# Last step of a fused convolution kernel: a transpose moved ahead of x4's low part, and a copy of x4 moved behind image 0's mixed values

## The edit

In step 7 Vector no longer makes the low part of x4 of image 1; in step 8 it makes it behind the transpose of pair 6's second image. In step 8 Scalar copies all eight groups of mixed values of image 0, and then x4 of image 1; before, that copy stood between the fourth and the fifth group.

```diff
@@ Scalar, step(s, odd, batch) @@
                 if is_last(s):
-                    take_mix(p, 0, range(4))
+                    take_mix(p, 0)
                     copy_4(1)
-                    take_mix(p, 0, range(4, 8))
                     take_mix(p, 1)
                     return
@@ Vector, step(s, odd, batch) @@
                 if is_last(s):
                     turn_s1(p - 1, 1)
+                    low_4(p, 1)
                     turn_back(p - 1, 0)
                     turn_back(p - 1, 1)
                     add_up(p - 1, 0, *before)
@@ Vector, end of step @@
                 else:
                     turn_s1(p, 0)
-                low_4(s, 1)
+                if not is_before_last(s):
+                    low_4(s, 1)
```

## The program it belongs to

```python
x1 = relu(conv2d(x, w1, b1, 2, 2))
x2 = relu(conv2d(concatenate((x, x1), 1), w2, b2, 2, 2))
x3 = relu(conv2d(concatenate((x, x1, x2), 1), w3, b3, 2, 2))
x4 = relu(conv2d(concatenate((x, x1, x2, x3), 1), w4, b4, 2, 2))
fea = relu(concatenate((x, x1, x2, x3, x4), 1))
fea = einsum('ij,bcjk,lk->bcil', H, fea, H)
x = conv2d(fea, w6, b6, 1, 1) + x            # x: (16, 32, 32, 32) float32
...
out = relu(_qconv(x, w1))                    # 4 bits: scale = max|x| / 7
out = relu(_qconv(out, w2, padding=1, groups=192))
out = _qconv(out, w3) + x
```

## Baseline

| what | before |
|---|---|
| time, median of 3 runs | 380.57 us (379.85 to 380.58) |
| profiled execution | 379.91 us |
| its span | 378.1 us |
| granted clock of TensorE | 1.0 |
| PE busy | 363.6 us (96%) |
| DVE busy | 283.2 us (75%) |
| ACT busy | 234.5 us (62%) |
| PE's share of the chain that ended last | 67% |

### Its profile

One profiled execution on the slowest core, in us unless ns is written; L12 is line 12 of the kernel. 1 busy time (PEld: TensorE's weight loads), 2 busy tenths in 40 slices (PEclk: granted clock), 3 DMA queues, 4 the chain that ended last, 5 costly groups with the idle time before them and its releaser, 6 DMA issues.

```text
span 378.1 us, 7791 instructions
## 1 busy us (share of the span) xinstructions
PE 363.6 (96%) x2891; PEld 268.1 (71%) x2891; DVE 283.2 (75%) x521; ACT 234.5 (62%) x380; POOL 13.5 (4%) x17
## 2 busy tenths in 40 slices
PE   8989899999999999999999999999989899999986
PEld 7768777878697879778886978797765453445533
DVE  5867678758938893697489478935986799677986
ACT  5446759545943874495459438743945997277871
POOL 6000000200030001000000000000000000000000
DMA  6947245215332612362253324134300000000005
GB/s 220 261 96 185 59 108 144 74 43 121 109 86 67 155 50 73 93 161 67 49 121 104 90 69 111 33 71 103 80 2 2 0 0 3 0 4 2 2 30 194
DMA packets 19678, 30.67 MB, mean 81 GB/s; under 512 B 4544, under 2 KB 11840, under 8 KB 19648
## 3 DMA queue, kind: packets, MB, share of 16 engines
q1 hardware_dynamic: 19008, 29.35, 29.5%
q10 hardware_dynamic: 640, 0.92, 1.1%
HBM read 10.86 MB, written 2.10 MB: 34 GB/s over the span
## 4 chain that ended last, share of the span: by engine, by line
PE 67%; DVE 13%; ACT 7%; DMA 7%; issue 4%; SPq 1%; DVEq 0%; ACTq 0%
PE sums_ps L777 22%; PE mix_ps L879 12%; PE ps L1395 9%; DMA D<-D 6%; PE mix_ps L908 5%; PE sums_ps L835 5%; PE mix_ps L883 4%; PE mix_ps L835 3%; DVE part L511 3%; PE ps L1447 3%; ACT q_I L1088 2%; ACT q_I L1090 2%; DVE part L517 2%; DVE D L502 2%; DMA x_own<-in_x_pads 1%
## 5 line engine op out<-in xcount | busy, mean ns | idle before, releaser
L777 PE MATMUL sums_ps<-D,w_hl 128*128 128x480 f32 (+1 forms) x504 | 118.2, 388 | 1.5 <-DMA D<-D 1.3
L777 PEld LDWEIGHTS sums_ps<-D,w_hl 128*128 128x128 f32 x504 | 93.2, 188 | 27.5 <-issue 5.9
L879 PE MATMUL mix_ps<-mix_hl,F_hl 128*128 128x288 f32 x360 | 64.3, 296 | 1.0 <-ACT Y L402 1.0
L402 ACT ACTIVATE Y<-mix_ps 128x288 f32<-128x288 f32 x120 | 49.0, 411 | 23.3 <-PE mix_ps L883 11.6
L879 PEld LDWEIGHTS mix_ps<-mix_hl,F_hl 128*128 128x128 f32 x360 | 55.3, 190 | 2.8 <-ACT Y L402 1.6
L340 ACT ACTIVATE r<-sums_ps,bias_sb 64x512 f32<-64x512 f32 x28 | 19.2, 684 | 42.3 <-PE sums_ps L777 42.1
L511 DVE TENSOR_TENSOR part<-mix_ps,part 64x512 f32<-64x512 f32 x16 | 11.1, 694 | 37.0 <-PE mix_ps L835 36.7
L883 PE MATMUL mix_ps<-mix_hl,X 96*128 96x288 f32 x120 | 35.3, 298 | 0.0
L1395 PE MATMUL ps<-q_q,diag 64*64 64x512 bf16 x576 | 33.4, 389 | 0.1
L360 ACT ACTIVATE D<-part 64x512 fp32r<-64x512 f32 x16 | 10.7, 669 | 32.2 <-DVE part L517 32.2
L1096 ACT ACTIVATE q_I<-ps,w_bias 128x1024 f32 x20 | 21.2, 1111 | 14.5 <-PE ps L1395 14.5
(11 more groups left out here) (143 smaller groups left out, 506.2 us busy)
## 6 DMA issues: line engine op xcount, KB each, us to landing
D<-D SPq DMA_DIRECT2D x88, 112.0 KB, 2.3
x_own<-in_x_pads SPq DMA_DIRECT2D x16, 256.0 KB, 3.3
F<-r SPq DMA_DIRECT2D x64, 64.0 KB, 2.0
F<-in_x_mix SPq DMA_DIRECT2D x16, 128.0 KB, 2.5
F<-part SPq DMA_DIRECT2D x32, 64.0 KB, 2.0
xb<-in_x_res SPq DMA_DIRECT2D x8, 256.0 KB, 2.9
out<-q_res SPq DMA_DIRECT2D x7, 256.0 KB, 2.0
w_raw<-in_w_conv SPq DMA_DIRECT2D x6, 192.0 KB, 3.9
```

Source lines behind the costliest of these rows:

```text
L402: nc.scalar.activation(Y[:, u, g], banks(p, u)[:, g % 4, 0:MIX], ACT.Copy).then_inc(y_out, 1)
L777: last = nc.tensor.matmul(tap_out(conv_sums(s, u)[:, bank, :], d), w_hl[:, wp, n, d, :], tap_in(D[f][u][:, xp], d), start=start and d == 1 ...
L879: nc.tensor.matmul(y, F_hl[u][:, xp, h, k], mix_hl[:, wp], start=n == 0, stop=False, skip_group_check=True)
```

## On the chip

New time over old: 0.9964, so close to no change.

The changed kernel takes 378.87 us (median of 10 runs, 377.73 to 379.89); the kernel before took 380.11 us beside it (median of 10, 379.52 to 381.46). The ratio is 0.9964 with a 95% interval of 0.9948 to 0.998: faster by 1.4 us, between 0.8 and 2.0 us. The medians differ by 1.24 us.

The account below looks back on a forecast made before the run. The prediction took the kernel near 278 us as bound by a handover from Vector to TensorE. TensorE starts 1.2 us earlier, about 1.15 us is kept: 380.57 - 1.15 = 379.4 us, range 378.7 to 380.2.

Parts of the forecast that it names:

- The wait: Ahead of pair 6's row transform: Vector's transpose runs before the 1.38 us low part, so TensorE starts 1.2 us earlier.
- Scalar's order: Column transform of image 0: Scalar's last four copies, moved ahead of x4, let it start at 278.95 instead of 279.1.
- The work pushed back: Low part, two short transposes and x4 copy, needed at image 1's mixing near 280.8: 0.6 us or more to spare.
- The shift downstream: After pair 6's row transform: each stage shifts with TensorE, so about 1.15 us is kept.
- The strongest counter-case: Vector limits behind the low part, its sum moving only 0.6 us: half the gain or more lost, 380.7 us with spread.

## Review

### Why the prediction was right, and which of its terms were off

The forecast was 379.4 us with 1.15 us gained; measured were 378.87 us, with 1.24 us between the medians of the two kernels (ratio 0.9964, 0.9948 to 0.998). The time came out 0.5 us under the forecast mostly because the forecast subtracted from 380.57 us, the median of three runs, and the kernel before had a median of 380.11 us in ten. The main cause of the gain is that TensorE no longer waits for Vector's transpose of pair 6's second image, which before stood behind 1.38 us of low-part work that was needed only later. The wait came to 1.17 us of idle time ahead of the row transform, and it is gone; the stretch from the start of the last mixing to the end of the last sum fell from 20.76 to 19.52 us. Point by point:

- The wait. The forecast read the transpose as held by the low part of x4 in front of it (1.38 us) and let TensorE start 1.2 us earlier. Measured were 1.25 us earlier, counted from its last mixing product. With Vector's order alone changed, the stretch was 0.96 us shorter (the kernel took 379.44 us beside 380.61 us, ratio 0.998 with an interval that reaches 1.000). With the low part made twice ahead of the transpose, so 1.37 us more Vector work, the wait grew from 1.17 to 2.58 us, the stretch by 1.41 us, and the kernel took 383.81 us (ratio 1.0072, clear of 1.000).
- Scalar's order. The forecast said that it gives nothing by itself and unlocks the rest. With Scalar's order alone changed, the kernel took 380.72 us beside 380.61 us and the stretch stayed at 20.76 us; behind Vector's half it adds 0.28 us. This term was mis-sized: the forecast had the column transform held from 278.95 to 279.1, 0.15 us. With Vector's order alone changed, the column transform started 6.20 us into the stretch, 0.14 us after the last copy's end where the forecast had 0.07 (279.1 against 279.03), and with both halves at 5.88, where the forecast had 5.98 (278.95 - 272.97). So it was held by 0.32 us, and 0.28 of that reached the end.
- The work pushed back. The forecast gave it 0.6 us or more of slack at the mixing of image 1. It had a little more: the two short transposes took 0.76 us, not 0.88, as they no longer waited for the row transform, ended at 280.93, and the mixing started at 281.93, 1.0 us later. With 1.37 us of Vector work added ahead of them the mixing came 0.61 us later in the stretch, so 0.76 us of this could be used. The tighter place was the next one, the transpose of image 0's column transform and the row transform behind it. The forecast gave no slack for it. The transpose ended at 283.68 and TensorE needed it at 284.26, 0.58 us later. The same 1.37 us cost 0.85 us of the stretch, which puts the slack at 0.52 us.
- The shift downstream. The forecast let every later stage move with TensorE. The mixing of image 1 starts 1.24 us earlier in the stretch (7.74 against 8.98), and the end of the last sum 1.24 us earlier. Nothing was given back.
- The strongest counter-case, Vector as the new limit behind the low part, named the place with the least slack and had a size wrong. Vector's sum of pair 6 and the transpose of image 0 behind it came forward by 0.98 us, not 0.6, and in the changed kernel TensorE waits for none of Vector's work between the mixing of image 0 and the second half of the mixing of image 1.

Not settled is what the clock contributed to the measured difference. The ratio's middle is 1.4 us and the last step explains 1.24; the interval, 0.8 to 2.0 us, holds both. Nine of the changed kernel's ten runs have a mean clock of 0.999 or more, and the clocks of the ten runs of the kernel before are not on record. The experiments give no sign that the change itself keeps the clock up: in the three kernels with the new order of Vector 15 of 36 runs have 0.996 or less, and of the 48 runs of the kernel before beside them 21. So one in ten may be good luck, and with an interval of 0.8 to 2.0 us it is in part chance that the medians differ by the same 1.24 us as the stretches.

Nor was it found why the halo transfer at the start of the program lands at different times. With the low part made twice ahead of the transpose, the profiled execution came 1.53 us later than before to the last step with an added tile and the clock at 1.00, and 2.50 us later without the tile and with the clock at 0.50 over 24 to 26 us.

### What to carry to other kernels

When an engine's list holds both a job with a waiting consumer and a job that is due later, compare their due times and not the order in which their inputs are ready: here 1.38 us of early-ready work stood in front of a transpose that TensorE waited 1.17 us for. Look for the second queue that would take over as the wait (here Scalar's copies, 0.28 us) and move it in the same edit, and check the slack of what is pushed back at every later consumer, not only at the first. Where two profiled executions differ at their start, compare a stretch between two marks inside them: the spans here were equal at 378.1 us while the edited stretch had shrunk by 1.24 us.

### What the runs showed of the hardware

- A longer wait of TensorE can cost more than its own length. Behind 2.59 us of idle time the granted clock fell from 1.00 to 0.50 in one execution (1.2 instead of 2.4 GHz), came back within four microseconds, and made the stretch 1.52 us longer than in a kernel with the same work ahead of its transpose, where it stayed at 1.00 behind 2.58 us. At the start of the program it fell behind 1.88 us of idle time, to 0.63 over four microseconds, and stayed at 1.00 behind 1.80 us in another kernel. Of 14 runs of the two kernels whose profiled wait was 2.6 us, ten have a mean clock of 0.991 or less; of 48 runs of the kernel before, whose profiled wait was 1.17 us, none is below 0.994. The Trainium skill (TensorE: Matmul & The Clock Gate, in Part 1: The HAM clock gate) says that the clock has two levels, half and full, set by how busy TensorE has recently been. In one-microsecond windows of the execution that fell behind 2.59 us, the clock is 1.00, then 0.65, 0.50, 0.50 and 0.65, then 1.00, which agrees with two levels and a change within each window of 0.65; the fall came behind idle time, as the page has it.
- The clock goes with much of the spread between the runs of one and the same kernel. Of 31 runs of the kernel before, 15 had a mean clock of 0.999 or more and a median of 380.14 us, and 16 had less and a median of 381.47 us.
- The arrival of one halo transfer at the start, 0.80 us later, became 2.35 us of delay with the clock's fall, as the 18 products behind it took 5.83 instead of 4.28 us; 1.22 us were left at the last step. In another kernel, where the transfer released TensorE 1.15 us later and the clock stayed at 1.00, the 18 products took 4.28 us.
